# A message-passing layer: a loop body of eight turns, and Pool's addition of beta moved behind the negated mean

**Trace summary.** One profiled execution on the slowest core, in us unless ns is written; L12 is line 12 of the kernel. 1 busy time (PEld: TensorE's weight loads), 2 busy tenths in 40 slices (PEclk: granted clock), 3 DMA queues, 4 the chain that ended last, 5 costly groups with the idle time before them and its releaser, 6 DMA issues.

```text
span 548.7 us, 16029 instructions
## 1 busy us (share of the span) xinstructions
PE 515.1 (94%) x3184; PEld 419.0 (76%) x3185; DVE 515.3 (94%) x2013; ACT 500.5 (91%) x1675; POOL 361.7 (66%) x408
## 2 busy tenths in 40 slices
PE   3699999999999999999999999999999999999980
PEld 2578878788788788788887777878888788788870
DVE  6889999999999999999999999999999999999952
ACT  2289999999999999999999999999999999999981
POOL 5657666667667667666676666766676677677631
PEclk9999999999999999999999999999999999999995
DMA  4356566565565555555655555555565565565311
GB/s 125 109 164 198 181 189 184 169 184 178 170 178 178 174 177 173 181 179 163 191 181 160 181 163 176 171 178 178 165 188 180 161 190 178 163 185 182 118 41 54
DMA packets 102105, 91.07 MB, mean 166 GB/s; under 512 B 13160, under 2 KB 89445, under 8 KB 102084
## 3 DMA queue, kind: packets, MB, share of 16 engines
q0 software_dynamic: 15760, 51.43, 28.5%
q1 hardware_dynamic: 86324, 39.41, 25.4%
HBM read 65.19 MB, written 25.60 MB: 165 GB/s over the span
## 4 chain that ended last, share of the span: by engine, by line
PE 87%; DVE 7%; issue 2%; ACT 1%; POOL 1%; DVEq 0%; ACTq 0%; POOLq 0%
PE agg_ps L998 22%; PE h_ps L1021 15%; PE y_ps L1031 14%; PE h_ps L1011 11%; PE h_ps L1012 8%; PE h_ps L1013 8%; PE x_ps L984 8%; DVE result L835 1%; DVE stats L758 1%; DVE x_hat L791 1%; DVE one_hot L816 1%; ACT squares L581 0%; DVE agg_lo L809 0%; PE agg_ps L911 0%; DVE mean_var L767 0%
## 5 line engine op out<-in xcount | busy, mean ns | idle before, releaser
L300 POOL TENSOR_TENSOR result<-result,x_keep 128x512 f32<-128x512 f32 x97 | 122.7, 1265 | 90.3 <-DVE result L835 90.3
L998 PE MATMUL agg_ps<-one_hot,edges 128*128 128x88 f32 (+1 forms) x1176 | 144.7, 273 | 0.1
L998 PEld LDWEIGHTS agg_ps<-one_hot,edges 128*128 128x128 f32 x1176 | 140.3, 193 | 0.4 <-issue 0.4
L1031 PEld LDWEIGHTS y_ps<-w3c,h 128*128 128x128 f32 x784 | 102.8, 191 | 48.2 <-issue 45.9
L464 POOL TENSOR_TENSOR x_keep<-x_in,beta_all 128x512 f32 (+1 forms) x98 | 127.0, 1297 | 15.4 <-issue 8.6
L835 DVE SCALAR_TENSOR_TENSOR result<-y_ps,rstd,gamma_all 128x128 f32<-128x128 f32 x392 | 109.3, 338 | 0.2
L1031 PE MATMUL y_ps<-w3c,h 128*128 128x128 f32 x784 | 103.4, 275 | 1.4 <-ACT y_ps L573 1.4
L1021 PE MATMUL h_ps<-h,w2s 128*128 128x512 f32 x196 | 104.2, 613 | 0.1
L581 ACT ACTIVATE squares<-y_ps 128x128 f32<-128x128 f32 x392 | 102.3, 280 | 0.0
L305 POOL DMA_DIRECT2D out_dram<-result x97 | 54.6, 563 | 61.3 <-POOL result L300 61.3
L530 ACT ACTIVATE x_hat<-x_in,neg_mean,rstd 128x128 f32<-128x128 f32 x196 | 85.2, 484 | 0.0
(11 more groups left out here) (108 smaller groups left out, 757.1 us busy)
## 6 DMA issues: line engine op xcount, KB each, us to landing
edges<-in_edge_attr_dram SPq DMA_DIRECT2D x588, 64.0 KB, 1.9
x_in<-in_x_dram POOLq DMA_DIRECT2D x98, 256.0 KB, 2.9
out_dram<-result POOLq DMA_DIRECT2D x97, 256.0 KB, 2.5
dst_i<-in_dst_dram SPq DMA_DIRECT2D x1, 195.3 KB
out_dram<-result SPq DMA_DIRECT2D x1, 168.0 KB
w<-in_L_gnn_W_dram SPq DMA_DIRECT2D x2, 64.0 KB, 2.4
dst_win<-in_dst_dram,row_i POOLq DMA_INDIRECT x5, 2.6
w2s<-in_L_gnn_W_dram SPq DMA_DIRECT2D x1, 64.0 KB, 2.6
```

Source lines behind the costliest of these rows:

```text
L300: eng.tensor_tensor(r, r, kept(t), ALU.add).then_inc(s_out, 1)
L998: last = pe.matmul(sums[:, :, q:q + n], edges[:, t.ring(EDGE_BUFS), w, :], hots[:, w, :, 0:n], start=True, stop=True)
L1031: last = pe.matmul(y[:, r * P:(r + 1) * P], h2[:, t.ring(PAIR), r * P:(r + 1) * P], w3c[:, :], start=False, stop=(r == ROWS - 1), skip_gro ...
```

**Old kernel.**

- median of 3 runs: 550.84 us (550.4 to 551.57)
- profiled execution: 550.34 us, span 548.7 us, mean granted TensorE clock 0.989
- busy share of the span: PE 94%, DVE 94%, ACT 91%, POOL 66%
- busy in the window 350 to 450 us: PE 99.3, DVE 98.4, ACT 97.6, POOL 69.4 us
- Pool's addition to the result, start to start, inside the loop body: 5.13 us (65.12, 70.26, 75.39)
- the same distance, across a loop edge: 5.44 us (75.39 to 80.83)
- `agg_lo` on VectorE, wholly beside Pool's addition to the result: 0.67 us at 488.58; mean of all 98: 0.678
- Pool's addition to the result, start to start, behind the loop: 4.81 to 4.95 us (498.41, 503.22, 508.06, 513.00, 517.95)

**Reference program.**

```python
# x: 50000 x 128, edge_attr: 18750 x 128, dst sorted
h = jnp.maximum(_layernorm(x, axis=-1), 0.0)
agg = jax.ops.segment_sum(edge_attr, dst, num_segments=50000)
h = jnp.concatenate([h, agg], axis=-1)
h = jax.nn.relu(h @ W1 + b1)          # 256 -> 128
h = jax.nn.relu(h @ W2 + b2)
h = h @ W3 + b3
return x + _layer_norm(h, ln_gamma, ln_beta)
```

**Change tried.** UNROLL becomes 8, so the loop takes 80 turns in 10 iterations and four more turns are written out behind it. In Pool's turn the load of x is issued ahead of `keep_x`, and `keep_x` waits until VectorE has written the negated means of the group that VectorE is normalising in this turn.

```diff
-UNROLL = 4
+UNROLL = 8
...
+            def wait_for_scaling(t):
+
+                if not there(t):
+                    return
+                pool.wait_ge(s_nmean, t.g + 1)
+
             def keep_x(t):
...
                 def turn(at):
                     wait_for_slot(at(LOAD_X_AHEAD))
+                    load_x(at(LOAD_X_AHEAD))
+                    wait_for_scaling(at(2))
                     keep_x(at(3))
-                    load_x(at(LOAD_X_AHEAD))
                     if not is_last(at(-2)):
                         add_and_store(at(-2))
```

**Outcome.** New time over old: 0.9712, so faster.

The changed kernel takes 535.8 us (median of 5 runs, 535.29 to 536.04) against 551.57 us before (5 runs, 550.4 to 552.67): ratio 0.9712, 95% interval 0.970 to 0.9723, so about 15.8 us faster. The profiled executions differ in their spans by 14.5 us (548.7 and 534.2).

What follows compares the result with a forecast made beforehand. VectorE was taken to bound the loop, without idle time and partly blocked by Pool. From 550.8 us, +0.8 for the turns and -4.3 for openings and moved turns gave 547.3; predicted 547.5 us, range 541 to 557.

Steps and rivals of the forecast that it cites:

- eleven openings of an iteration fewer: Loop edge: 10 iterations instead of 21, an opening turn taking 5.44 us against 5.13; -3.3 us.
- four turns out of the loop: Behind the loop: four turns move out of it, where a turn takes 4.84 to 4.95 us; about -1 us.
- the term put at nothing: Turns inside the longer body: no gain from the body's length was forecast for them.
- the two hold-ups: VectorE's loop turn: neg_mean and the x_hat pair wait for Pool's additions; -0.25 and +0.26 us a turn after the change.
- the x_hat pair's hold-up: VectorE's x_hat pair ends behind Pool's addition to the result, which the new order delays; +0.26 us a turn.
- a price for beta's addition: Pool, behind neg_mean: semaphore and register work delay beta's addition by 0.33 us; the result's addition showed 0.27.
- The cancelling: VectorE's loop turn: neg_mean's gain and the x_hat pair's loss nearly cancel; +0.01 us a turn, +0.8 over 80 turns.
- the freed neg_mean: VectorE's neg_mean no longer waits for Pool's addition of beta; -0.25 us a turn.
- VectorE's idle wait: Opening turn of an iteration: 0.21 us of its 5.44 us is VectorE waiting idle.
- The hold-up itself: VectorE beside Pool's additions: neg_mean and the x_hat pair are held up, the scaling of y is expected undisturbed.

**Why the prediction was wrong.**

The prediction said 547.5 us, with a range of 541 to 557; measured were 535.8, a gain of 15.8 us where 3.3 were forecast.

**The main cause.** The gain is register work that left Pool's loop. With eight turns in the body and eight slots of `x_keep`, the slot is a constant, and Pool has no address to compute in a register between the semaphore of VectorE's scaling and the addition to the result. With the longer body alone, Pool's order unchanged, the kernel took 533.3 us; with Pool's loop alone at eight turns 534.4 us; with that and the slot put back into a register, by a ring of 16 slots, 554.6 us. The addition started 0.09 us behind the scaling with a constant slot, 0.27 before and 0.32 with the ring of 16; a turn took 4.97, 5.13 and 5.20 us.

**The step that failed: what a longer body changes.** The prediction gave the longer body two terms, eleven openings of an iteration fewer (-3.3 us) and four turns out of the loop (-1 us), and left a turn inside the body at its 5.13 us. With the longer body alone the gain was 18.2 us (551.5 to 533.3), not 4.3, and 12.8 of them are the term put at nothing: 80 turns that fell from 5.13 to 4.97 us. The prediction treated the two parts of the change as independent and never asked what UNROLL = 8 does to `t.g & 7`. The trace of the kernel before held the warning: in the turns written out behind the loop, whose slot is a plain number, the addition already started 0.09 us behind the scaling, and the prediction used their 4.84 to 4.95 us without asking why they are short.

**What bounds a turn: half seen.** That VectorE has no idle time in a turn and that part of its busy time is blocking was right, but the prediction then added up the two hold-ups (neg_mean, the x_hat pair) as costs of VectorE. In the kernel before, the turn was a closed chain through Pool. From one addition of beta to the next, by the rows: the addition 1.28 us (from 485.71), neg_mean ends 0.04 later (487.03), the scaling 1.02 more (488.05), 0.27 to the result's addition (488.32), that 1.26, then 0.67 to the store's issue, the issue 0.56 and 0.03: 5.13 us, the measured turn. The chain closes with

```profile
490.25 0.56 POOL L305 DMA_DIRECT2D out_dram<-result  x1 [0.68 <-POOL result L300]
490.84 1.28 POOL L464 TENSOR_TENSOR x_keep<-x_in,beta_all 128x512 f32 x1
```

By this chain the x_hat pair's hold-up cost nothing, as neg_mean would have waited for Pool anyway (no run tried that by itself), and each tenth that Pool spends between the scaling's semaphore and its addition is a tenth of the turn. With 0.09 in place of 0.27 the chain gives 4.95 us; 4.97 were measured. The prediction had the 0.27 us in hand and used it only as a price for beta's addition.

**The new order: right for a body of four turns.** The prediction took 0.33 us from the end of neg_mean to the start of beta's addition and let the two hold-ups nearly cancel, +0.8 us in all. With the new order alone and four turns in the body the distance is 0.34 us on average (0.24 to 0.41 by turn) and the kernel took 552.4 us against 551.5, 0.9 more. The cancelling is as forecast, its two halves are smaller: the freed neg_mean lets the scaling start 0.17 us earlier and not 0.25, as the held-up instruction had overlapped the next one, and the x_hat pair lasts 0.17 longer (0.93 against 0.76) and not 0.26. That both were too large by nearly the same amount is luck.

**The new order in the body of eight turns: 2.5 us slower.** The whole change took 535.8 us (ratio 0.9712, interval 0.970 to 0.9723), the longer body alone 533.3 (0.9671, 0.9655 to 0.9688). Five of its eight turns take 4.91 to 4.99 us against 4.97. But in two, Pool has a register instruction and one more wait left behind the wait for neg_mean, in front of beta's addition, which then starts 0.24 us behind neg_mean (74.38 to 74.62), and the turn takes 5.07; and its opening turn takes 5.27 against 5.09. Over eight turns it is 40.06 against 39.9 us, about 1.5 us in ten iterations. One long turn in the middle takes 7.18 us against 6.11, and no run tells why.

**The openings: near in size, wrong in place.** The prediction gave 3.3 us for eleven openings fewer, and put 0.21 of an opening's 0.3 us on VectorE's idle wait. With eight turns in every loop but Pool's, VectorE opens 10 iterations instead of 21 and the time is unchanged, 551.1 us (ratio 0.9996, interval 0.9986 to 1.0005); every fourth turn still takes 5.41 us. What counted was 0.28 us on Pool: its branch and the register work behind it, for the slot among other things. With all loops at eight turns, the old order and a constant slot an opening costs 0.12 us. So the openings fell from 21 times 0.28 to 10 times 0.12, by 4.7 us; the turns in the body by 12.8 us; and the four turns that leave the loop gain 0.2 each or less. That sums to 18 us, and with the longer body alone the kernel gained 18.2.

**The hold-up itself: right.** The prediction said that neg_mean and the x_hat pair wait for Pool's additions and that the scaling of y does not. Both hold: with beta's addition moved ahead of neg_mean and nothing to wait for, neg_mean took up to 1.14 us and ended 0.03 behind Pool's addition, and the kernel took 593.0 us in a single run, 57 more; beside the scaling, Pool's addition left it at the 1.13 us that it takes alone. The Trainium skill says in "SBUF — State Buffer", section "Who interferes with whom", that a VectorE instruction with two SBUF inputs contends with a GpSimd instruction that reads SBUF, and so does one in a 2-port mode; that there whoever issues first gets the shared ports for the whole instruction; and that outside those modes an instruction with at most one SBUF input does not contend. These traces agree for neg_mean (two SBUF inputs, 1.14 us) and for the scaling (the other input in PSUM, 1.13 us). The x_hat pair has one tensor input; the traces show its hold-up (0.74 us in the loop, 0.59 behind it) and not its mode.

**What stays open.** In every run one turn in the middle takes 6.1 to 7.2 us. Pool then stands still in front of a load's issue, 2.75 us long after the change and 1.76 before; no run tells why. That turn takes 7.18 us after the change and 6.27 before. And whether a turn of 4.91 us is held by TensorE, which is 99.96% busy between 350 and 450 us, or still by VectorE, at 98.45%, was not tried; the share alone cannot tell, as TensorE showed 99.26% in the kernel before too, with turns of 5.13 us.

**What to carry to other kernels.**

When an unroll factor changes, look at every ring whose size did not divide it before and divides it now (or the reverse): the slot turns into a constant (or into register work), and if that work stands behind a semaphore in a chain that closes on itself, its 0.2 us are paid in every turn. Where two engines hold each other up, write down the closed chain of one turn and see that it sums to the measured turn, before adding up hold-ups; 5.13 us came out here from six rows. And try the parts of a change alone: here one part brought everything, and the other took 2.5 us of it back.

**What the runs showed of the hardware that was not expected.**

- Register instructions between a satisfied semaphore and Pool's addition cost 0.18 us (start 0.27 us behind the releasing instruction against 0.09), and 0.23 with one register instruction more. Busy time does not show them; in the timeline they are idle time that bears the name of the releaser.
- Register instructions cost nothing where Pool runs them beside its own work: in front of beta's addition they ran beside the store's issue (485.28 to 485.39, the issue 485.13 to 485.69), and the addition started 0.02 us behind it.
- The edge of Pool's loop cost 0.28 us in each iteration with the slot computed in a register, and 0.10 or less with a constant slot. VectorE's edge showed as 0.21 us of idle time and cost nothing in the kernel before, as its chain ran through Pool.
- An instruction of VectorE with 128x2 elements was held up for 1 us by one of Pool's and passes as 1.14 us of busy time. A minimum of 0.13 and a median of 0.38 us for the same shape in the kernel before was the sign of it.
